# Loading the MLP's first weights and normalising its first chunk during the last attention span

### What does this kernel compute?

```
x = layernorm(x + attn(x))            # 16 heads, layer "0 attn"
x = layernorm(x + ffn(x))             # two layers l = 0, 1 of:
    h = shift_token(x)                # second half of the channels one token back
    q, k, v = split(h @ wqkv)         # 8 heads of 64; l2norm, xpos rotation
    x = x + local_attention(q, k, v) @ wo        # windows of 512, one window back, causal
    h = layernorm(shift_token(x)) * lg + lb
    a, g = split(h @ w1 + b1)         # 2 x 2730
    x = x + (a * gelu(g)) @ w2 + b2
```

### What was edited?

The attention's buffers are laid out anew: what is dead by span 7 lies in the first 122176 bytes of the region, and W1S, H2B, XC and the LayerNorm's buffers of the MLP lie over it. In span 7 GpSimd issues the 13 loads of W1 (blocks 0 to 6), sums chunk 0's tiles (blocks 4 to 11) and splits the sums (block 12); ScalarE issues chunk 0's loads (blocks 1 to 4) and takes the root (block 16); TensorE adds over the partitions (block 15, into other PSUM banks); VectorE makes the moments (block 16) and normalises (blocks 17 to 19, and after the last division). Chunks come by eight tile loads in place of two halves, issued behind the first eight gates. In the MLP the statistics move on by one gate and `last_apply` by two; SyncE issues xA first, then the store, then the next R. Of the rotation, the pairs of half-size products and sums become one instruction each.

```
+    EARLY = 122176
+    cur[0] = R0 + EARLY
+    WOF = ...    # then QT2, KT2, VRING and what span 7 still uses
...
# f1_pe
+                if W % 8 == 7 and b == 15:
+                    pe.wait_ge(p1_mx, nmax(4 * W + 3, 4) + 1)
+                    stat(pe, "ln", 8 * l)
...
# f1_dve
+                if w == 7 and b == 0:
+                    v.wait_ge(a_mm, FU[("tq", W, 3)][0] + 1)
+                    v.memset(XC[:].rearrange("p (m t) -> p m t", t=512)[:, 4:8, 0:1],
+                             0.0).then_inc(xc0, 1)
+                if w == 7 and b == 16:
+                    moments(v, "ln", 8 * l)
+                if w == 7 and b >= 17:
+                    ln_apply(v, 8 * l, b - 17)
         normalise(8 * l + 7, 3)
+        ln_apply(v, 8 * l, 3)
...
# f1_act
+                if W % 8 == 7 and 1 <= b < 5:
+                    if b == 1:
+                        a.wait_ge(x2_out, 16 * 8 * (8 * l + 1))
+                    load_xc(a, x_out, 8 * l, 2 * b - 2)
+                    load_xc(a, x_out, 8 * l, 2 * b - 1)
+                if W % 8 == 7 and b == 16:
+                    rstd(a, "ln", 8 * l)
...
# f1_pool
+                if W % 8 == 7:
+                    if b == 0:
+                        g.wait_ge(a_mm, FU[("tq", W, 3)][0] + 1)
+                    for n in range(13):
+                        if n // 2 == b:
+                            load_w1(g, l, n)
+                    if 4 <= b < 12:
+                        sum_tile(g, "ln", 8 * l, b - 4)
+                    if b == 12:
+                        halves(g, "ln", 8 * l)
...
+def load_xc(a, x_in, C, i):
+        c, n = C % 8, 2 * C + i // 4
...
+        if n > 0:
+            a.wait_ge(xc_in[i % 4], 16 * n)
+        d = 1 if i >= 4 else 0
+        o = 1 if d and c == 0 else 0
+        a.dma_start(XC[:, 512 * i + o:512 * i + 512],
+                    x_in[128 * i:128 * i + 128, 512 * c - d + o:512 * c + 512 - d]).then_inc(
+            xc_in[i % 4], 16)
...
# f2_dve
-                if l == 1 and c > 1 and j < 16 and j % 2 == 0:
-                    last_apply(C - 2, j // 2)
+                if l == 1 and c > 1 and 2 <= j < 18 and j % 2 == 0:
+                    last_apply(C - 2, j // 2 - 1)
...
# f2_sp
             for ct in range(8):
+                if l == 1 and ct < 7:
+                    load_a(C, ct + 1)
+                if C < 15:
+                    store_r(C, ct)
                 if ct < 6:
                     load_r(C, ct + 2)
-                if C < 15:
-                    store_r(C, ct)
-                if l == 1 and ct < 7:
-                    load_a(C, ct + 1)
```

More of the change, by code:

```diff
@@ L103, in build_nc @@
     WQKV = nxt("WQKV", (128, 8 * 1536), BF16)
-    WOF = nxt("WOF", (128, 4 * 1024), BF16)
     HT = [nxt(f"HT{i}", (128, 4096), BF16) for i in (0, 1)]
@@ L113, in build_nc @@
     KHB = nxt("KHB", (128, 2048), BF16)
+    SQ = [nxt(f"SQ{i}", (128, 512), BF16) for i in range(4)]
+    T1Q = nxt("T1Q", (128, 2048), BF16)
+    T2Q = nxt("T2Q", (128, 2048), BF16)
+    T1K = nxt("T1K", (128, 2048), BF16)
+    T2K = nxt("T2K", (128, 2048), BF16)
+    EARLY = 122176
+    assert cur[0] <= R0 + EARLY
+    cur[0] = R0 + EARLY
+    WOF = nxt("WOF", (128, 4 * 1024), BF16)
     QT2 = [nxt(f"QT2_{i}", (128, 2048), BF16) for i in (0, 1)]
@@ L116, in build_nc @@
     VRING = [nxt(f"VRING{i}", (128, 4 * 520), BF16) for i in range(3)]
-    SQ = [nxt(f"SQ{i}", (128, 512), BF16) for i in range(4)]
     MXN = [nxt(f"MXN{i}", (128, 8), BF16) for i in (0, 1)]
@@ L122, in build_nc @@
     KSC = nxt("KSC", (128, 64), F32)
[L123 to L126, removed]
     raw0 = cur[0]
@@ L137, in build_nc @@
     W1S = nxt("W1S", (128, 8 * 5460), BF16)
-    W2S = nxt("W2S", (128, 22 * 1024), BF16)
-    ACTB = nxt("ACTB", (128, 22 * 512), BF16)
     H2B = nxt("H2B", (128, 4096), BF16)
@@ L148, in build_nc @@
     HL = [nxt(f"HL{i}", (128, 512), BF16, at=at_s1 + (4096, 5120, 0, 1024)[i]) for i in range(4)]
-    GTMP = [nxt(f"GTMP{i}", (128, 512), F32) for i in (0, 1)]
     MU2 = nxt("MU2", (128, 512), F32)
     RS2 = nxt("RS2", (128, 512), F32)
+    assert cur[0] == R0 + EARLY
+    W2S = nxt("W2S", (128, 22 * 1024), BF16)
+    ACTB = nxt("ACTB", (128, 22 * 512), BF16)
+    GTMP = [nxt(f"GTMP{i}", (128, 512), F32) for i in (0, 1)]
     MUF = nxt("MUF", (128, 512), F32)
@@ L787, in scale @@
                 v.wait_ge(inb_ok, 2 * W + which + 1)
-            v.wait_ge(rot_add, 8 * W + 4 * which + tt + 1)
+            if tt % 2 == 0:
+                v.wait_ge(rot_add, 4 * W + 2 * which + tt // 2 + 1)
             v.tensor_tensor(hb, hb, INB[:, c0:c0 + 8].rearrange("p (g o) -> p g o", o=1)
@@ L911, in drain @@
                 if i == 0 and W % 8 > 0:
-                    a.wait_ge(rot_u, 16 * W - 8 + 8 * which)
+                    a.wait_ge(rot_u, 12 * W - 6 + 6 * which)
                 if s >= 4:
@@ L994, in rotate @@
                 g.wait_ge(a_ev, FU[("kq"[which], W, 2 * half + 1)][0] + 1)
-                for t in (0, 1):
-                    g.tensor_tensor(u4[:, t], x4[:, t], t1[:, t].broadcast_to([128, 8, 64]),
-                                    ALU.mult).then_inc(rot_u, 1)
+                g.tensor_tensor(u4, x4, t1.broadcast_to([128, 2, 8, 64]),
+                                ALU.mult).then_inc(rot_u, 1)
             elif part == 1:
@@ L1006, in rotate @@
             else:
-                g.wait_ge(rot_u, 4 * n + 4)
+                g.wait_ge(rot_u, 3 * n + 3)
                 if half == 0 and W % 8 > 0:
                     g.wait_ge(a_mm, FU[("tk" if which == 0 else "tq", W - 1, 3)][0] + 1)
-                for t in (2 * half, 2 * half + 1):
-                    d = slice(512 * t, 512 * t + 512)
-                    g.tensor_tensor(hb[:, d], ur[:, d], vr[:, d], ALU.add).then_inc(rot_add, 1)
+                g.tensor_tensor(hb[:, s], ur[:, s], vr[:, s], ALU.add).then_inc(rot_add, 1)
         def select(W, b):
@@ L1080, in build_nc @@
     w2_pad = sem("w2_pad"); act_pad = sem("act_pad")
-    xc0 = sem("xc_column0"); xc_in = sem("xc_in"); st_sq = sem("stat_square"); st_tile = sem("stat_tile"); hl_ok = sem("stat_halves"); st_mm = sem("stat_mm")
+    xc0 = sem("xc_column0"); xc_in = [sem(f"xc_in{i}") for i in range(4)]; st_sq = sem("stat_square"); st_tile = sem("stat_tile"); hl_ok = sem("stat_halves"); st_mm = sem("stat_mm")
     st_ev = sem("stats_drained"); st_m2 = sem("stats_mean2"); st_ac = sem("stats_rstd")
@@ L1106, in rows @@
         return 128 if j < 20 else 106 if j == 20 else 64
-    def f2_pe(pe, l, x_in, x_out):
[L1110 to L1119, removed]
+    SUMB = ((3072, 3584), (512, 1024))
@@ new lines, in stat, with moments @@
+    def stat(pe, kind, q):
+        n = SETS[(kind, q)]
+        if n > 0:
+            pe.wait_ge(st_ev, n)
+        pe.wait_ge(hl_ok, 4 * n + 4)
+        for i in range(4):
+            c = SUMB[q % 8 == 0 and kind == "ln"][i // 2]
+            m = pe.matmul(PS[:, c:c + 512], ONEBB[:], HL[i][:], start=(i % 2 == 0),
+                          stop=(i % 2 == 1))
+        m.then_inc(st_mm, 1)
+    def moments(v, kind, q):
+        mu, rs = (MU2, RS2) if kind == "ln" else (MUF, RSF)
+        n = SETS[(kind, q)]
+        b1, b2 = SUMB[q % 8 == 0 and kind == "ln"]
+        v.wait_ge(st_mm, n + 1)
+        v.tensor_scalar(mu[:], PS[:, b1:b1 + 512], 1.0 / D, None, ALU.mult).then_inc(st_m2, 1)
+        v.wait_ge(st_m2, 2 * n + 1)
+        v.tensor_tensor(rs[:], mu[:], mu[:], ALU.mult).then_inc(st_m2, 1)
+        v.wait_ge(st_m2, 2 * n + 2)
+        v.scalar_tensor_tensor(rs[:], PS[:, b2:b2 + 512], 1.0 / D, rs[:], ALU.mult,
+                               ALU.subtract).then_inc(st_ev, 1)
@@ new lines, in ln_apply @@
+    def ln_apply(v, C, h):
+        n = 8 * C + 2 * h
+        x2 = XC[:, 1024 * h:1024 * h + 1024].rearrange("p (m t) -> p m t", t=512)
+        if h == 0:
+            v.wait_ge(st_ac, 2 * SETS[("ln", C)] + 2)
+        for k, (t, op) in enumerate(((MU2, ALU.subtract), (RS2, ALU.mult))):
+            if k == 1:
+                v.wait_ge(xn, n + 1)
+            v.tensor_tensor(x2, x2, t[:].rearrange("p (o t) -> p o t", o=1)
+                            .broadcast_to([128, 2, 512]), op).then_inc(xn, 1)
+        v.wait_ge(xn, n + 2)
+        for mc in (2 * h, 2 * h + 1):
+            m = v.tensor_scalar(H2B[:, mc * 512:mc * 512 + 512], XC[:, mc * 512:mc * 512 + 512],
+                                SM[C // 8]["lngT"][:, mc:mc + 1], SM[C // 8]["lnbT"][:, mc:mc + 1],
+                                ALU.mult, ALU.add)
+        if h == 3:
+            m.then_inc(h2, 1)
@@ new lines, in rstd @@
+    def rstd(a, kind, q):
+        n, rs = SETS[(kind, q)], RS2 if kind == "ln" else RSF
+        a.wait_ge(st_ev, n + 1)
+        a.activation(rs[:], rs[:], AF.Ln, bias=EPS).then_inc(st_ac, 1)
+        a.wait_ge(st_ac, 2 * n + 1)
+        a.activation(rs[:], rs[:], AF.Exp, scale=-0.5).then_inc(st_ac, 1)
+    def load_xc(a, x_in, C, i):
+        c, n = C % 8, 2 * C + i // 4
+        if i == 0:
+            if c == 0:
```

(109 more changed lines are left out.)

### Where does the old version spend its time?

How to read it: one execution, slowest core, us unless ns; L and a number is a source line. 1 busy time by engine, 2 the same in 40 slices (tenths; PEclk the granted TensorE clock), 3 DMA queues, 4 the chain that set the end, 5 groups by cost and what they waited for, 6 DMA issues and landing times.

```text
span 5451.2 us, 108317 instructions; the slowest of 8 cores (5413.7 to 5451.2 us)
## 1 busy us (share of the span) xinstructions
PE 4828.9 (89%) x41648; PEld 2487.4 (46%) x41648; DVE 2144.7 (39%) x3152; ACT 2823.4 (52%) x3385; POOL 1544.5 (28%) x1638
## 2 busy tenths in 40 slices
PE   7999999999999994798849999995899659999997
PEld 3555555555555552455414444442455324444443
DVE  1122222222222214677623333333677524555554
ACT  4999999999999992455401111111555311111111
POOL 0000000000000002666452223302666445555552
PEclk9999999999999997899969999997999879999998
DMA  6000000100000004122291121105122482333332
GB/s 110 2 9 33 9 33 10 40 23 19 33 2 33 2 33 109 41 81 68 93 160 47 60 68 59 47 31 118 48 79 79 116 124 66 100 99 103 103 107 97
DMA packets 201909, 339.63 MB, mean 62 GB/s; under 512 B 21612, under 2 KB 67692, under 8 KB 200384
## 3 DMA queue, kind: packets, MB, share of 16 engines
q1 hardware_dynamic: 118496, 223.60, 12.1%
q0 software_dynamic: 66016, 75.56, 9.5%
q10 hardware_dynamic: 16896, 33.55, 1.9%
HBM read 309.65 MB, written 98.57 MB: 75 GB/s over the span
## 4 chain that ended last, share of the span: by engine, by line
PE 52%; ACT 23%; DVE 7%; issue 7%; DMA 6%; POOL 4%; ACTq 1%; SPq 0%; DVEq 0%; POOLq 0%
ACT P L470 22%; PE PS L1133 21%; PE PS L1149 6%; PE PS L610 5%; PE PS L260 4%; PE PS L283 3%; DMA XA<-xA 3%; PE PS L298 2%; PE PS L703 2%; PE PS L635 2%; PE PS L662 1%; PE PS L692 1%; DVE XC L1191 1%; PE PS L724 1%; DVE H2B L1195 1%
## 5 line engine op out<-in xcount | busy, mean ns | idle before, releaser
L470 ACT ACTIVATE P<-PS 128x1024 bf16<-128x1024 f32 x2048 | 1905.5, 1077 | 59.4 <-PE PS L283 54.8
L1133 PE MATMUL PS<-H2B,W1S 128*128 128x512 bf16 x5504 | 1214.7, 383 | 67.6 <-DVE H2B L1195 37.3
L298 PEld LDWEIGHTS PS<-VVT,P 128*128 128x128 bf16 x16384 | 771.0, 98 | 276.2 <-issue 31.8
L1133 PEld LDWEIGHTS PS<-H2B,W1S 128*128 128x128 bf16 x5504 | 542.2, 99 | 735.2 <-issue 99.2
L298 PE MATMUL PS<-VVT,P 128*128 128x65 bf16 x16384 | 828.2, 194 | 23.4 <-DVE ATOK L412 22.9
L283 PE MATMUL PS<-QV,KV 64*128 64x512 bf16 x4096 | 806.4, 385 | 21.3 <-ACT P L470 17.3
L1303 ACT ACTIVATE GTMP<-PS,B1G 128x512 f32<-128x512 f32 (+1 forms) x352 | 241.8, 687 | 975.4 <-PE PS L1133 975.2
L1149 PE MATMUL PS<-ACTB,W2S 128*128 128x512 bf16 x2816 | 616.9, 380 | 33.6 <-DVE R L1218 33.6
L1208 DVE SCALAR_TENSOR_TENSOR ACTB<-PS,B1A,GTMP 128x512 bf16<-128x512 f32 (+1 forms) x352 | 263.3, 750 | 790.9 <-PE PS L1133 728.3
L945 ACT ACTIVATE PX<-PS 128x1024 bf16<-128x1024 f32 (+3 forms) x312 | 309.2, 991 | 303.9 <-PE PS L703 292.3
L610 PE MATMUL PS<-WQKV,HT 128*128 128x512 bf16 x1536 | 365.5, 384 | 109.4 <-POOL HT L1036 104.8
(11 more groups left out here) (149 smaller groups left out, 5577.5 us busy)
## 6 DMA issues: line engine op xcount, KB each, us to landing
W1S<-w POOLq DMA_DIRECT2D x20, 1024.0 KB, 49.6
RT<-xT SPq DMA_DIRECT2D x8, 2048.0 KB, 8.9
xA<-RT SPq DMA_DIRECT2D x64, 256.0 KB, 2.0
XRW<-xA SPq DMA_DIRECT2D x8, 2048.0 KB, 8.6
xB<-XRW SPq DMA_DIRECT2D x64, 256.0 KB, 2.0
R<-xB SPq DMA_DIRECT2D x64, 256.0 KB, 2.9
xC<-R SPq DMA_DIRECT2D x64, 256.0 KB, 2.0
XRW<-xC SPq DMA_DIRECT2D x8, 2048.0 KB, 8.6
```

The source lines that it names most:

```text
L298: m = pe.matmul(PS[:, ab + qs * 65:ab + qs * 65 + 65], P4[kc % 4][:, g * 512 + qs * 128:g * 512 + qs * 128 + 128], VVT[p % 2][:, g * 2080 ...
L470: a.activation(P4[B % 4][:], PS[:, c0:c0 + 1024], AF.Exp, scale=1.0 / 1024.0).then_inc(p_exp, 1)
L1133: m = pe.matmul(PS[:, b:b + 512], W1S[:, wa:wa + 128], H2B[:, mc * 512:mc * 512 + 512], start=(mc == 0), stop=(mc == 7))
```

### What were the times without the change?

| | before |
|---|---|
| time, median of 3 (lowest to highest) | 5452.09 us (5450.89 to 5453.64) |
| profiled execution: time, span | 5452.76 us, 5451.2 us |
| granted TensorE clock, mean of the span, by core | 0.950 to 0.955 |
| busy: PE, ACT, DVE, POOL | 4828.9, 2823.4, 2144.7, 1544.5 us |
| layer 0, last matmul of the attention begins; first W1 matmul | 2720.07 us; 2808.30 us |
| between them on GpSimd: first W1 issue; first sum; last half ends | 2725.24; 2756.67; 2787.72 us |
| one tile's square, its add (GpSimd), median | 1039, 1266 ns |

### Did it help?

Faster: a run takes 2.4% less time than it did.

The changed kernel takes 5318.58 and 5320.57 us, against 5450.89 to 5453.64 us: a ratio of 0.9757 with a 95% interval of 0.9728 to 0.9785, so 2.4% faster.

What follows compares the result with a forecast made beforehand. It took TensorE's standstill between attention and MLP, and layer 1's MLP waits, as the time to win: 5452 - 108 (54 per layer) - 38 = 5306 us, 8 in 10 between 5265 and 5350.

Steps and rivals of the forecast that it cites:

- The gap loses 82 us, 4 us of fence stay: Between each attention and its MLP: of about 86 us in which TensorE stands still, 82 could go and 4 stay.
- Span 7 grows by 28 us, of which 20 for GpSimd's sums ahead of the masks, 5 for VectorE, 3 for transfers: Attention's span 7: delayed masks add about 20 us, VectorE's normalising about 5, transfers sharing DMA engines with W1 about 3.
- 45 us per stage change against 54: Each layer's change from attention to MLP: a net gain of 54 us kept per layer, 108 in all.
- DMA engines are shared: Span 7: transfers that now share the DMA engines with W1 add about 3 us.
- Layer 1's MLP: 38 of 64 us of waits go, by xA's place in the queue and the late normalising: Layer 1's MLP: TensorE waits 33.6 us for residuals and 30.4 for first gates; 38 of the 64 go.
- The step by xA: Layer 1's MLP: xA issued before the store, with the late normalising two gates on, takes off 38 of 64 us.
- The merged rotations are worth nothing: The rotation's merged instructions: worth nothing either way.

### Why was the prediction right, and where its steps were not?

The forecast was 5306 us (5265 to 5350); measured were 5320.57 and 5318.58 us. The main cause of the gain is that TensorE no longer stands still for 86 us between an attention and its MLP: the gap, from the last output projection to the first W1 matmul, fell to 12.8 us in both layers. 28 us of that came back in span 7, which took the eight spans from 433.0 to 461.0 us, so that each stage change won about 45 us; layer 1's MLP won 42 more and the end lost 4.

- **The gap loses 82 us, 4 us of fence stay.** It lost 73. Two things were not seen. The MLP can't start before all engines have passed the fence, and GpSimd's drain there ended only as W1 had landed, 104 us after its first load was issued. And SyncE waited 7.1 us for the last stores, beside W1's transfer, where they had taken 2.65.
- **Span 7 grows by 28 us, of which 20 for GpSimd's sums ahead of the masks, 5 for VectorE, 3 for transfers.** It grew by 28, but that is luck: the division was wrong, and so was the view that the growth lies on the path. With the sums cut to 8 of 512 columns the spans were 9 to 12 us shorter and the time did not fall (5321.56 us at best): the gap grew from 12.8 to 24.5 and 28.9 us, because W1 took as long as ever. With W1's loads moved behind the fence and the sums whole, the spans were 16 us shorter, and only 12 us of growth were left. So the loads of W1 were the larger part: beside them chunk 0's tiles took 9.0 us to land in place of 3.7 and held ScalarE for 6.4 us, and the 2 MB of the last residual took 20.3 us in place of 9.7, which held TensorE for 4.9 us. How much of the 16 us is GpSimd's time for issuing the loads, and how much of the growth TensorE's lower clock (0.81 in place of 1.00 from 2663 to 2690 us), no run shows.
- **What bounds the stage change is W1's transfer up to the fence.** With the small sums, taking GpSimd's drain out of the fence alone took 33 us off the median core's span (5320.8 to 5287.5 us), and the matmuls started 28 us before W1 had all landed. It is the wait that the forecast didn't have among its terms. That the net came out near (45 us per stage change against 54) is luck: with the whole sums, GpSimd left the fence only 3 to 6 us after the last stores had landed, so that what the sums cost was hidden behind the transfer.
- **DMA engines are shared.** They were full (a share of 1.00 to 1.14) from W1's first load to the end of span 7. The Trainium skill says in "DMA: Bandwidth & Descriptors", section "Issuing engines are not separate DMA queues", that transfers of all issuing engines run on the same 16 engines and interleave. The trace agrees: SyncE's load of the residual took twice its time beside GpSimd's W1.
- **Layer 1's MLP: 38 of 64 us of waits go, by xA's place in the queue and the late normalising.** The sum came out (42.4 us less in the stage, 4.3 more at the end), but partly by luck. The step by xA failed: with SyncE's old order put back alone the stage took 912.2 us as against 912.0. With the late normalising put back two gates earlier it took 926.8 us, so that this edit alone was worth 14.8; with both put back 934.8 us, 22.8 in all. The waits for residuals, of which the forecast took part off, stayed at 34 us; those for the first gates went from 30.4 to 1.0 us. With them went slow matmuls that no wait lists: 48 of them took 12.43 us after a stop of 5.49 us, and 10.52 before it. The 19 us that are left lie with loads by tiles and later statistics, of which the forecast said nothing: with the tile loads, and both other edits undone, VectorE waited 21.4 to 25.9 us for the late normalising's tiles in place of 37.1 to 38.4, but no run undid the two alone.
- **The merged rotations are worth nothing.** No run undid them, but nothing showed against it: from the last W1 matmul of layer 0 to the first output projection of layer 1 the time went from 221.1 to 223.3 us.

### What carries over to other kernels?

Before a load is moved ahead of a barrier, ask what the barrier waits for: here one engine's drain lasted until its weights had landed, so that the early load set the end of the stage, and cutting the work that seemed to fill it won nothing. Let each matmul wait for its own piece of the weights, and let nothing else wait for the transfer. When weights come in beside other work, count the small transfers whose landing someone waits for: here, with the DMA engines full, they took two to three times as long.

### What did the runs show of the hardware?

- GpSimd's drain ended within about 1 us of the landing of the last of its W1 loads, in two kernels (2766.9 and 2767.5 us; 2764.0 and 2764.6 us), 35 and 55 us after its last computing instruction. Whether it waits for the data or for something in their issue that ends with them, the runs don't tell apart; a memset with the semaphore in its place let the fence go.
- Beside GpSimd's W1 loads, a 2 MB load that SyncE issued took 19.1 to 22.8 us to land on the eight cores, 8.5 to 9.7 us without them.
- After a stop of 5.49 us the granted clock of a 15 us window around the next matmuls was 0.78, between the levels of 1.2 and 2.4 GHz, and the 48 matmuls behind it took 1.9 us longer. The length of a stop alone doesn't tell what follows: with the late normalising put back alone, stops of 1.65, 2.54 and 2.75 us left the next 47 or 48 matmuls at 10.52 us, and stops of 2.52 and 3.22 us were followed by 12.21 us.
